# Dense source rows as exact bf16 parts: X streamed past fp16 panels as weights, in 14 groups of three steps

## What was changed

- `X` is split into three bf16 parts that add up to it exactly. The top part is the upper half of each float32 word; TensorE forms the rest with the unit matrix, ScalarE writes it as `x_mid`, and what is left over goes into the lower half of the word. There are 25 such cuts for each layer, four ahead of the steps and four in each of the first steps.
- The dense product takes the panels, now fp16, as weights and streams a tile's words whole (512 bf16 columns) and then `x_mid` (256 bf16 columns). The product comes out the other way round, so ScalarE copies it and TensorE turns it with four float32 products of 128 columns for each group.
- A group now takes three steps in place of four, and starts three steps later; there are 14 groups. 320 tiles are counted and 464 gathered, so a layer has 58 steps. The last dense step is step 47, in place of 55.
- The low half of `X` is overwritten, so `X` is loaded again from DRAM with `Y` when the last group is done. From the sixth tile on, the transposes of `X` are made of six bf16 products in place of two of float32.
- `acc` is cleared by ScalarE in place of GpSimd.

```diff
-PANEL_TILES = ((8, 9), (4, 21), (2, 74))
-GROUP_PANELS = ((1, 1, 6),) * 9 + ((0, 2, 6), (0, 4, 4)) * 2
-WINDOW = 4
-ADDS = 2
+PANEL_TILES = ((8, 9), (4, 21), (2, 82))
+GROUP_PANELS = ((1, 1, 6),) * 9 + ((0, 2, 6), (0, 4, 4)) * 2 + ((0, 0, 8),)
+WINDOW = 3
+LEAD = 3
+ADDS = 3
...
-    assert ST * GROUP + TD == ET and WINDOW * (ND + 1) < ST and NT <= ST and ST % 2 == 0
+    assert ST * GROUP + TD == ET and WINDOW * (ND + 2) + LEAD <= ST and NT <= ST and ST % 2 == 0
...
-    SLICES = DC * NT
+    cut = [(i, 2) for i in range(NT - 2, 0, -2)] + [(0, 1)]
+    EARLY, PER_STEP = 4, 4
+    assert len(cut) <= EARLY + PER_STEP * (WINDOW + LEAD)
+    cut_of = {j: k for k, (i, n) in enumerate(cut) for j in range(i, i + n)}
+    turned_whole = [cut_of[i] >= EARLY + PER_STEP * i + PER_STEP // 2 for i in range(NT)]
...
-            units_at[WINDOW * w + u * WINDOW // len(units)].append((w,) + unit)
+            units_at[WINDOW * w + LEAD + u * WINDOW // len(units)].append((w,) + unit)
         for k in range(WINDOW):
-            slices_at[WINDOW * (w + 1) + k] = (w, SLICES * k // WINDOW, SLICES * (k + 1) // WINDOW)
+            slices_at[WINDOW * (w + 1) + LEAD + k] = (w, NT * k // WINDOW, NT * (k + 1) // WINDOW)
...
-        w, k = st // WINDOW - 2, st % WINDOW
-        return [(w, ADDS * k + j) for j in range(ADDS)] if 0 <= w < ND and ADDS * k < PANELS else []
+        w, k = (st - LEAD) // WINDOW - 2, (st - LEAD) % WINDOW
+        return [(w, j) for j in range(ADDS * k, min(ADDS * k + ADDS, PANELS))] if 0 <= w < ND else []
...
-        panel = yflat.rearrange("p (b h n) -> p b h n", b=2, h=NT)
+        panel = yflat[:, 0:NT * P].bitcast(F16).rearrange("p (b h n) -> p b h n", b=2, h=NT)
+        x_mid = yflat[:, NT * P:2 * NT * P].bitcast(BF16).rearrange("p (t d) -> p t d", t=NT)
+        x_halves = X[:, :, :].rearrange("p t d -> p (t d)").bitcast(BF16).rearrange("p (t d k) -> p t d k", t=NT, k=2)
+        x_low, x_top = x_halves[:, :, :, 0], x_halves[:, :, :, 1]
+        x_parts = (x_top, x_mid, x_low)
+        x_ends = x_halves.rearrange("p t d k -> p t (d k)")
+        prods = [yflat[:, NT * P // 2 * b:NT * P // 2 * b + 2 * D] for b in range(2)]
+        last_step = {WINDOW * (w + 2) + LEAD - 1: w for w in range(ND)}
...
+                    if L == 1:
+                        sp.dma_start(X[:, SEVEN * k:SEVEN * (k + 1), :], tile_rows(h_d, P * SEVEN * k, SEVEN, P)
+                                     ).then_inc(x_again, 16)
+                    elif k < SEVEN - 1:
+                        sp.dma_start(X[:, SEVEN * k:SEVEN * (k + 1), :], tile_rows(x, P * SEVEN * k, SEVEN, P)
+                                     ).then_inc(x_again, 16)
+                    else:
+                        sp.dma_start(X[:, SEVEN * k:NT - 1, :], tile_rows(x, P * SEVEN * k, SEVEN - 1, P)
+                                     ).then_inc(x_again, 16)
+                        sp.dma_start(X[0:LAST, NT - 1, :], x[P * (NT - 1):N, :]).then_inc(x_again, 16)
...
-                    if L == 0 and t == 2 * GROUP:
-                        pool.memset(acc[:, :, :], 0.0).then_inc(acc_step, 1)
...
+            pool.wait_ge(x_again, 16 * (SEVEN + 1))
             in_pairs(pool, NT, stage)
-            for b in range(2):
-                pool.wait_ge(sums_staged[b], (NT + 1 - b) // 2)
-            pool.memset(acc[:, :, :], 0.0).then_inc(acc_step, 1)
...
-                               ACT.Copy).then_inc(xT_ready, 1)
+                               ACT.Copy, scale=1.0 if turned_whole[i] else -1.0).then_inc(xT_ready, 1)
+            def keep_product(L, st):
+                if st in last_step:
+                    w = last_step[st]
+                    act.wait_ge(prod_made, ND * L + w + 1)
+                    act.activation(prods[w % 2], DB[w % 2][:, 0:2 * D], ACT.Copy).then_inc(prod_kept, 1)
+            def keep_mids(L, first):
+                for k in range(first, min(first + 2, len(cut))):
+                    i, n = cut[k]
+                    act.wait_ge(rest_made, len(cut) * L + k + 1)
+                    act.activation(x_mid[:, i:i + n, :].rearrange("p t d -> p (t d)"), DB[k % 2][:, 0:n * D], ACT.Copy
+                                   ).then_inc(mid_made, 1)
+            def keep_lows(L, first):
+                for k in range(first, min(first + 2, len(cut))):
+                    i, n = cut[k]
+                    act.wait_ge(low_left, len(cut) * L + k + 1)
+                    act.activation(x_low[:, i:i + n, :].rearrange("p t d -> p (t d)"), DB[k % 2][:, 0:n * D], ACT.Copy
+                                   ).then_inc(low_made, 1)
...
+            def clear_sums(cols):
+                n = cols.stop - cols.start if isinstance(cols, slice) else 2 * P
+                return act.activation(acc[:, :, cols], small[:, 12:13].unsqueeze(2).to_broadcast([P, DC, n]), ACT.Copy)
             act.wait_ge(fill_set, 2)
+            clear_sums(slice(0, ACCW)).then_inc(acc_step, 1)
+            for k in range(0, EARLY, 2):
+                keep_mids(0, k)
+                keep_lows(0, k)
             for st in range(ST):
+                first_cut = EARLY + PER_STEP * st
                 if st < NT:
                     act.dma_start(y_d[2 * P * st:2 * P * (st + 1), :].rearrange("(p r) d -> p r d", p=P),
                                   zero_s[:, :].unsqueeze(1).to_broadcast([P, 2, D])).then_inc(y_cleared, 16)
+                keep_mids(0, first_cut)
+                keep_lows(0, first_cut)
...
+                keep_mids(0, first_cut + 2)
+                keep_product(0, st)
                 keep_part(0, st)
                 if st < NT:
                     act.wait_ge(prep_mm, st + 1)
                     wait_count(act, ys_stored, 16 * st)
                     act.activation(ys[:, :], MB[:, 0:D], ACT.Copy).then_inc(prep_done, 1)
+                keep_lows(0, first_cut + 2)
...
+                if len(tiles) == 2:
+                    clear_sums(ds(P * tiles[0], 2 * P))
+                else:
+                    clear_sums(slice(P * tiles[0], ACCW)).then_inc(acc_step, 1)
...
+            keep_mids(1, 0)
+            for k in range(4):
+                act.wait_ge(h_stored[k], 16 * (NG7 if k < 3 else 1))
+            keep_lows(1, 0)
+            for k in range(2, EARLY, 2):
+                keep_mids(1, k)
+                keep_lows(1, k)
             for st in range(ST):
+                first_cut = EARLY + PER_STEP * st
+                keep_mids(1, first_cut)
+                keep_lows(1, first_cut)
                 keep_panels(1, st)
                 if st < NT:
                     turned_x(1, st)
+                keep_mids(1, first_cut + 2)
+                keep_product(1, st)
                 keep_part(1, st)
+                keep_lows(1, first_cut + 2)
...
+            act.wait_ge(x_again, 16 * (2 * SEVEN + 1))
...
+            def rests(L, first):
+                for k in range(first, min(first + 2, len(cut))):
+                    i, n = cut[k]
+                    q = len(cut) * L + k
+                    if L == 0:
+                        for g in sorted({i // SEVEN, (i + n - 1) // SEVEN} - groups_in):
+                            pe.wait_ge(x_in[g], 32 if g == SEVEN - 1 else 16)
+                            groups_in.add(g)
+                    if k > 1:
+                        pe.wait_ge(low_made, q - 1)
+                    o = DB[k % 2][:, 0:n * D]
+                    pe.matmul(o, ident[:, :], X[:, i:i + n, :].rearrange("p t d -> p (t d)"), start=True, stop=False)
+                    pe.matmul(o, minus_i[:, :], x_top[:, i:i + n, :].rearrange("p t d -> p (t d)"),
+                              start=False, stop=True).then_inc(rest_made, 1)
+            def lows(L, first):
+                for k in range(first, min(first + 2, len(cut))):
+                    i, n = cut[k]
+                    pe.wait_ge(mid_made, len(cut) * L + k + 1)
+                    pe.matmul(DB[k % 2][:, 0:n * D], minus_i[:, :], x_mid[:, i:i + n, :].rearrange("p t d -> p (t d)"),
+                              start=False, stop=True, skip_group_check=True).then_inc(low_left, 1)
+            for k in range(0, min(EARLY, 8), 2):
...
-                for j in range(max(a, lo), min(b, hi)):
-                    c, h = j // NT, j % NT
-                    if j == 0:
+                for h in range(max(a, lo), min(b, hi)):
+                    if h == 0:
                         pe.wait_ge(evac_done, 2 * (NPAN * L + panels_by[w]))
                         if w > 1:
                             pe.wait_ge(acc_step, acc_dense[L][w - 2])
-                        if L == 0 and w == 0:
-                            for k in range(SEVEN):
-                                pe.wait_ge(x_in[k], 16 if k < SEVEN - 1 else 32)
-                    last = pe.matmul(DB[w % 2][:, c * P:(c + 1) * P], X[:, h, c * P:(c + 1) * P], panel[:, w % 2, h, :],
-                                     start=(h == 0), stop=(h == NT - 1))
-                    if j == SLICES - 1:
```

(89 more changed lines are left out.)

## The program it belongs to

```python
def _L0_gnn_ref(x, edge_index, weight, bias):
    src, dst = (edge_index[0], edge_index[1])
    summed = jax.ops.segment_sum(x[src], dst, num_segments=n)
    deg = jax.ops.segment_sum(jnp.ones_like(src, dtype=x.dtype), dst, num_segments=n)
    agg = summed / jnp.maximum(deg, 1.0)[:, None]
    out = jnp.concatenate([x, agg], axis=-1) @ weight
    out = out / jnp.linalg.norm(out, axis=-1, keepdims=True)
    return out + bias
...
def _forward(feats, W_gc, b_gc, W_res, b_res, Wg, bg, w1, b1, w2, b2, gamma, beta, src, dst):
    h = feats * jax.lax.rsqrt(deg_out)[:, None]
    m = jax.ops.segment_sum(h[src], dst, num_segments=n) * jax.lax.rsqrt(deg_in)[:, None]
    x = (m @ W_gc + b_gc) + (feats @ W_res + b_res)
    core = _moe_ff(x, Wg, bg, w1, b1, w2, b2)
    y = x + core
    return (y - mean) * jax.lax.rsqrt(var + BN_EPS) * gamma + beta
...
x = _layernorm(x + _L0_gnn_ref(x, edge_index, L0_gnn_weight, L0_gnn_bias), axis=-1)
x = _layernorm(x + _L1_gnn_ref(x, ...), axis=-1)
```

## Where the time went without the edit

| what | value |
|---|---|
| median of 3 runs | 2233.81 us (2229.65 to 2237.92) |
| profiled execution | 2232.49 us, span 2230.6 us |
| PE busy | 1886.5 us, 85% of the span |
| DVE busy | 1286.5 us, 58% |
| ACT busy | 605.2 us, 27% |
| POOL busy | 1378.5 us, 62% |
| dense products (L1095) | 630.0 us busy |
| row gathers (L707), two layers | 535.7 and 476.2 us busy, 480 each |

### Its profile

The page is one execution under the profiler, slowest core; times in us unless marked ns, Lnnn a source line. Parts: engine busy times, 40 slices in busy tenths (PEclk is TensorE's granted clock), DMA queues, the critical chain, the costliest instruction groups (busy, mean ns, idle before and its releaser), DMA issues.

```text
span 2230.6 us, 49652 instructions
## 1 busy us (share of the span) xinstructions
PE 1886.5 (85%) x15088; PEld 1546.9 (69%) x15088; DVE 1286.5 (58%) x3827; ACT 605.2 (27%) x1544; POOL 1378.5 (62%) x1353
## 2 busy tenths in 40 slices
PE   1799999999997746999999999877618999989757
PEld 0588888888886432788888888646517777878535
DVE  6988888888875494455555455216713333333295
ACT  0222222222220343222222222024342222222227
POOL 5677777777777665777777777735753444444300
PEclk7799999999997787999999999979859999999959
DMA  5344444344435105334433433532128775476763
GB/s 183 90 131 131 121 124 126 118 126 129 128 110 185 60 15 183 114 112 114 116 114 113 116 114 112 180 113 55 45 61 259 244 230 171 137 240 188 227 207 116
DMA packets 217122, 304.32 MB, mean 136 GB/s; under 512 B 46418, under 2 KB 164233, under 8 KB 216956
## 3 DMA queue, kind: packets, MB, share of 16 engines
q0 software_dynamic: 58576, 146.85, 22.9%
q1 hardware_dynamic: 103388, 101.82, 14.3%
q10 hardware_dynamic: 54992, 53.49, 7.7%
HBM read 289.58 MB, written 57.83 MB: 156 GB/s over the span
## 4 chain that ended last, share of the span: by engine, by line
PE 62%; DVE 12%; DMA 9%; issue 7%; POOL 4%; SPq 2%; DVEq 2%; ACT 1%; POOLq 0%; another core or an unknown queue 0%; ACTq 0%
PE bank L1095 24%; DMA acc<-x_scratch,acc 6%; PE bank L1051 5%; PE bank L1131 4%; PE bank L1066 4%; PE bank L1113 4%; PE bank L1303 4%; PE bank L1294 4%; PE bank L1117 4%; POOL gath L707 3%; PE bank L1192 2%; DVE Y L1898 2%; DVE oh_lo L1481 1%; PE bank L1077 1%; DMA gath<-h_scratch,idx_t 1%
## 5 line engine op out<-in xcount | busy, mean ns | idle before, releaser
L707 POOL DMA_INDIRECT gath<-in_x_dram,idx_t x480 | 535.7, 1116 | 189.1 <-issue 136.5
L1095 PE MATMUL bank<-Y,X 128*128 128x128 f32 x5096 | 630.0, 277 | 0.0
L1095 PEld LDWEIGHTS bank<-Y,X 128*128 128x128 f32 x5096 | 613.5, 193 | 19.7 <-issue 2.5
L707 POOL DMA_INDIRECT gath<-h_scratch,idx_t x480 | 476.2, 992 | 172.6 <-issue 136.5
L837 ACT ACTIVATE Y<-bank 128x400 f32<-128x400 f32 (+1 forms) x416 | 184.2, 494 | 638.2 <-PE bank L1117 638.2
L1481 DVE TENSOR_TENSOR oh_lo<-iota_lo,lohi_t 128x512 bf16<-128x512 bf16 x392 | 268.4, 685 | 0.4 <-DVE flag_s L1455 0.2
L1515 DVE TENSOR_TENSOR acc<-acc,bank 128x256 f32 x240 | 101.0, 421 | 236.2 <-issue 219.4
L802 POOL DMA_INDIRECT y_scratch<-acc x96 | 97.6, 1017 | 212.2 <-DVE acc L1875 207.3
L1503 DVE TENSOR_SCALAR codes<-iota_code,code_t 128x784 bf16<-128x784 f16 x456 | 173.0, 431 | 61.9 <-PE bank L1117 60.3
L1303 PE MATMUL bank<-acc 128*128 128x256 f32 x768 | 198.8, 381 | 6.0 <-issue 5.8
L1051 PE MATMUL bank<-gath,sums_work 128*32 128x256 f32 x1920 | 171.5, 400 | 35.2 <-DMA gath<-h_scratch,idx_t 29.2
(11 more groups left out here) (244 smaller groups left out, 2456.4 us busy)
## 6 DMA issues: line engine op xcount, KB each, us to landing
acc<-in_L_gnn_w_dram SPq DMA_DIRECT2D x101, 512.0 KB
acc<-in_L_gnn_w_dram ACTq DMA_DIRECT2D x96, 512.0 KB
y_scratch<-bias_s ACTq DMA_DIRECT2D x49, 256.0 KB
y_scratch<-bias_s SPq DMA_DIRECT2D x98, 128.0 KB
Y<-y_scratch SPq DMA_DIRECT2D x14, 896.0 KB
acc<-in_L_gnn_b_dram ACTq DMA_DIRECT2D x96, 128.0 KB
gath<-in_x_dram,idx_t POOLq DMA_INDIRECT x480, 3.9
gath<-h_scratch,idx_t POOLq DMA_INDIRECT x480, 2.8
```

The source lines that it names most:

```text
L707: pool.indirect_dma_start(out=gath[:, half, k, :], out_offset=None, in_=table, in_offset=bass.IndirectOffsetOnAxis(ap=idx_t[:, TD + t:TD + ...
L1095: last = pe.matmul(DB[w % 2][:, c * P:(c + 1) * P], X[:, h, c * P:(c + 1) * P], panel[:, w % 2, h, :], start=(h == 0), stop=(h == NT - 1))
```

## Forecast, written ahead of the run

The prediction took TensorE and GpSimd as nearly level in the steps. About +41 - 45 = -4 us a layer, with perhaps a few us more off GpSimd's clearing, gave 2222 us, range 2190 to 2262 us.

## Measured

Change in run time: +7.4%.

The changed kernel takes 2398.66 us (median of 8), the kernel before 2233.1 us (8 runs beside it): ratio 1.0739, 95% interval 1.0721 to 1.0757. It is 165 us slower, and the forecast was 2222 us.

A forecast was written before the change was run, and what follows sets the result against it.

The forecast's parts named there:

- 768 bf16 columns take 0.33 us: Dense product on TensorE: 49/3 tiles of 768 columns take 5.3 us a step, against 5.5 us for 49 float32 instructions.
- A middle step becomes 0.65 us longer: Steps with dense work: more tiles built (+0.6 us), product turned (+0.3 us), dense work 0.2 us less; +26 us a layer.
- The dense work begins two steps later: Start of each layer: cuts of 1.3 us each fill steps without dense work, but the later start costs about +15 us.
- The light steps, the two lost steps and the earlier reload: Per layer: ten lighter steps, 464 gathers for 480, and Y's reload no longer at the very end; together -45 us.
- Light steps run at the pace of the gathers: Ten middle steps become light ones, paced by gathers alone, saving about 10 us in all.
- GpSimd's clearing between the layers: Between the layers: perhaps a few us more saved because GpSimd no longer does the clearing.
- The rival that was named, 2260 us: Longer middle steps and denser layer 1 one-hots cost 1 us a step, reload-slowed tail returns nothing; slower by over 0.5%: 0.29.

## Review

### Why the prediction was wrong

The main cause of the loss is the step of the PSUM addresses. (PSUM holds the sums that TensorE writes; a dense step is one that carries a share of the dense product of the panels with `X`, 16.3 of the 49 tiles of `X` in the changed kernel.) The product with the middle bf16 part was added to every second float32 word of the bank, the words that also hold the product with the upper half of each word of `X`, and such a product takes twice as long: 0.215 us for 256 columns in place of 0.107 us, at a granted clock of 1.00. With nothing changed but its target, 256 neighbouring words, the kernel took 2280.5 us, 1.016 times the kernel before, where the changed kernel is 1.074 times as long. That is 5.8 of the 7.4 per cent, some 130 us. With all three parts as products of their own, 256 columns each, the step alone made 2671.6 us (one run) out of 2275.3. The Trainium skill says in "PSUM — Partial Sum Buffer", Specifications (TRN2): "any non-contiguous AP slows matmuls significantly" (an AP is the access pattern, here of the output). The traces agree, and put the factor at 2 for a step of two words.

Point by point:

- **768 bf16 columns take 0.33 us, so a step carries a third more of the dense work in 0.2 us less.** This is the step that failed. A tile's pair took 0.43 us. The rate was taken from the panel products (384 columns in 0.16 us), which write to neighbouring words; the columns were counted and the output's access pattern in the diff was not looked at. Over the 16.3 tiles of a step the miss is 16.3 x 0.107 = 1.75 us. In layer 2 the dense step is 12.89 us with the stepped target and 11.15 us without: 1.74 us. In layer 1 it is 14.11 and 12.77 us, 1.34 us; VectorE is busy 355 of 400 us there in the version without the stepped target, against 325 with it, and PE waits for VectorE's one-hots, which takes the rest of the gain away. PE's waits for them from 160 to 560 us (total, number, longest), changed kernel and the one with the middle product in neighbouring words:

```profile
PE bank L1242 <- DVE oh_hi L1627: 7.3, 17, 0.8
PE bank L1242 <- DVE oh_hi L1627: 22.3, 28, 1.3
```

At 28 and 31 steps in 400 us that is 0.26 and 0.71 us a step.
- **A middle step becomes 0.65 us longer, +26 us a layer.** Without the slow writes this sum, a third more of the dense work and of the panel building and the turning of the product, was sized fairly for layer 2: 10.30 us before, 11.15 us with the middle product in neighbouring words, +0.85. (The step before was read as 10.6 us from one group; its mean over the 52 dense steps is 10.30 us.) For layer 1 it was too small: 11.65 to 12.77 us, +1.12. Even without the slow writes, 42 such steps cost 36 and 47 us.
- **The dense work begins two steps later, +15 us, and the cuts of `X` fill steps without dense work.** It was +26 us in layer 1 (99.9 to 126.3) and +25 us in layer 2 (44.0 to 68.9). The cuts did not only fill idle time: in front of the first dense product of layer 2, 34.0% of the chain that ended last is their float32 product on PE; in the kernel before, 42.5% of that chain were gathers.
- **The light steps, the two lost steps and the earlier reload give 45 us a layer.** With the middle product in neighbouring words, ten dense steps at the old length go away: 10 x 10.30 = 103 us in layer 2 and 116 us in layer 1. The longer stretch behind the last dense step takes 54 and 73 us of that, and the longer start 25 and 26 us. What is left is a gain of 24 and 17 us. The forecast had 45 - 15 = 30 us for the same sum. The stages behind the last gather took 755.5 us before and 756.6 us in the changed kernel, so the earlier reload of `Y` saved nothing there.
- **Light steps run at the pace of the gathers, about 10 us.** They do run at that pace, but 10 us is right for layer 2 alone. With all three parts as plain products of their own into neighbouring words (2275.3 us), 72 gathers took 90 us there, 1.25 us each and 10.0 us for the eight of a step (1.18 us was read from a window of 20 us that counts gathers cut by its ends). In layer 1, 28 took 40 us, 1.43 us each and 11.4 us for eight, hardly less than the 11.65 us of the old dense step. The ten steps lasted 95.9 us in layer 2 and 106.3 us in layer 1 with the middle product in neighbouring words, as some of their gathers are issued before the last dense product ends. In 100 us of that stretch of layer 1, with three plain products, the 28 gathers during which VectorE was idle took at most 0.96 us, the 41 beside its work 1.30 us on average and up to 2.45; why is not shown.
- **A few us more off GpSimd's clearing between the layers.** Nothing came of it. The clearing of 10.7 us is gone from GpSimd, but its first gather of layer 2 then waited 39.0 us for the rows of `h` in DRAM in place of 26.6 us, and the stretch between the layers stayed at 115 us.
- **The rival that was named, 2260 us**, had longer middle steps and a tail slowed by the doubled reload of `X` and `Y`. The first half was real; the second was not, as far as the added reload of `X` goes. With that reload left out, the same 72 gathers stood in the same 90 us, and the time was 2274.1 against 2275.3 us.

Why a slow product on PE came through in full shows in layer 2. Before, PE was busy 300 of 300 us, and GpSimd issued 77 gathers in 100 us with almost nothing but the 0.3 us of issue between them: the two were level. With the slow writes PE still hardly stops, 298 of 300 us busy. The window in both kernels (window, length, busy us and count of PE, PEld, DVE, ACT and POOL, then PEclk, DMA share, GB/s), before and after:

```profile
1060.00:1360.00 300.00, 300.00 (x2576) 257.07 (x2575) 154.82 (x433) 78.82 (x172) 229.75 (x231) 1.00 0.40 115
1060.00:1360.00 300.00, 298.21 (x1882) 185.21 (x1915) 148.28 (x420) 80.28 (x176) 177.53 (x183) 1.00 0.31 90
```

GpSimd waits for PE 127.5 us; with three plain products that wait is 42.5 us. Waits on GpSimd for gathers in layer 2, before, after, and with three plain products:

```profile
POOL gath L707 <- PE bank L1051: 9.4, 31, 0.3
```

```profile
POOL gath L742 <- PE bank L1171: 127.5, 54, 4.1
```

```profile
POOL gath L742 <- PE bank L1171: 42.5, 49, 1.7
```

Each line has the total, the number and the longest wait. They also show why the version without slow writes is still 1.4 per cent behind the kernel before. There the gathers ran almost without a gap from end to end. Here PE holds them up in the 42 dense steps, and in the ten behind, the order is turned round: GpSimd has no gap and PE idles. Sixteen gathers fewer do not make up for that. This last account is read from the traces alone; a schedule with the dense work spread over all steps was not tried, so how much of the 1.4 per cent it would bring back stays open. The reload of `X` is ruled out as its cause.

### What to carry to other kernels

Price a matmul by the access pattern of its output as well as by its columns: a target of every second float32 word doubled it here, while bf16 operands read in steps of two cost next to nothing. When parts of a word have to be recombined, put the step on the side that is read, and let all parts accumulate in the same neighbouring words; 3 x 256 columns then took the 0.33 us that 512 + 256 were meant to take, and half of the turning products fell away. And where two engines are level, look twice before moving work out of some steps into others: as the traces read here, each step lasted as long as the slower of the two, and the move lost on both sides.

### What the runs showed of the hardware that was not expected

- A bf16 product of 256 columns took 0.11 us into neighbouring PSUM words and 0.215 us into every second one, at a granted clock of 1.00 in both.
- fp16 weights with bf16 data ran at the pace of bf16 with bf16: 0.43 us for a pair of 512 and 256 columns in both with the stepped target, and 768 columns in 0.32 us without, where bf16 panel products take 0.16 us for 384.
- A second and a third load of the same 128 x 128 16-bit weights in front of products of 256 columns stayed hidden: three loads and products took 0.33 us, two loads for 512 + 256 columns 0.32 us.
- GpSimd's row gathers did not feel the other DMA traffic: 42 and 43 of them in 60 us at 178 and at 93 GB/s, 72 and 72 in 90 us at 252 and at 181 GB/s.
